# Sums of squares of two tiles at a time in a fused attention and feed-forward kernel

**Trace summary.** One profiled execution on the slowest core, in us unless ns is written; L12 is line 12 of the kernel. 1 busy time (PEld: TensorE's weight loads), 2 busy tenths in 40 slices (PEclk: granted clock), 3 DMA queues, 4 the chain that ended last, 5 costly groups with the idle time before them and its releaser, 6 DMA issues.

```text
span 1298.0 us, 20753 instructions; the slowest of 8 cores (1294.3 to 1298.0 us)
## 1 busy us (share of the span) xinstructions
PE 1263.2 (97%) x6700; PEld 579.8 (45%) x6700; DVE 699.3 (54%) x1445; ACT 670.8 (52%) x1056; POOL 311.5 (24%) x264
## 2 busy tenths in 40 slices
PE   5999999999999999999999999999999999999998
PEld 2444444444444444444444444445544444444454
DVE  2236555643444566234755673597426634745885
ACT  2233126543210367436853794576448747954774
POOL 0124443567744337230205200001100000010010
PEclk9999999999999999999999999999999999999999
DMA  8965755888864346876507259215875010494024
GB/s 260 191 199 142 234 163 147 236 236 226 318 225 123 123 115 219 248 178 263 194 1 266 69 127 198 55 66 163 228 210 179 1 65 1 109 190 91 1 98 163
DMA packets 71672, 205.21 MB, mean 158 GB/s; under 512 B 9400, under 2 KB 18184, under 8 KB 67472
## 3 DMA queue, kind: packets, MB, share of 16 engines
q1 hardware_dynamic: 46448, 124.91, 30.0%
q0 software_dynamic: 24832, 78.78, 24.8%
q10 hardware_dynamic: 288, 0.20, 0.1%
HBM read 175.65 MB, written 46.17 MB: 171 GB/s over the span
## 4 chain that ended last, share of the span: by engine, by line
PE 83%; DVE 4%; ACT 4%; DMA 3%; issue 3%; POOL 3%; SPq 1%; DVEq 0%; ACTq 0%; POOLq 0%
PE ps L588 23%; PE ps L603 17%; PE ps L466 9%; PE ps L492 8%; PE ps L454 8%; PE ps L625 6%; PE ps L520 6%; POOL POOLT L1329 1%; DMA POOLT<-wq 1%; DMA POOLT<-sc_t 1%; PE ps L393 1%; PE ps L556 1%; PE ps L442 1%; PE ps L631 1%; PE ps L633 1%
## 5 line engine op out<-in xcount | busy, mean ns | idle before, releaser
L588 PE MATMUL ps<-POOLT 128*128 128x512 bf16 x1536 | 343.0, 379 | 0.0
L588 PEld LDWEIGHTS ps<-POOLT 128*128 128x128 bf16 x1536 | 146.2, 98 | 180.3 <-issue 10.9
L603 PE MATMUL ps<-POOLT 128*128 128x512 bf16 x1024 | 223.7, 379 | 0.0
L1190 ACT ACTIVATE POOLT<-ps,SM 128x512 bf16<-128x512 f32 x192 | 131.2, 683 | 139.9 <-PE ps L588 139.6
L1130 ACT ACTIVATE POOLT<-POOLT,CF 128x512 bf16<-128x512 bf16 x192 | 154.7, 807 | 42.1 <-DVE POOLT L872 41.5
L896 DVE TENSOR_TENSOR POOLT<-POOLT 128x512 bf16<-128x512 bf16 x192 | 88.1, 459 | 158.0 <-ACT POOLT L1190 157.6
L603 PEld LDWEIGHTS ps<-POOLT 128*128 128x128 bf16 x1024 | 99.9, 98 | 120.8 <-issue 0.9
L872 DVE TENSOR_TENSOR POOLT<-POOLT 128x512 bf16<-128x512 bf16 x192 | 131.5, 685 | 29.1 <-ACT POOLT L1148 29.1
L908 DVE SCALAR_TENSOR_TENSOR POOLT<-ps,SM,POOLT 128x512 f32<-128x512 f32 x128 | 95.7, 748 | 59.8 <-PE ps L603 59.8
L520 PE MATMUL ps<-POOLT 128*128 128x512 bf16 (+3 forms) x640 | 125.4, 351 | 0.0
L625 PE MATMUL ps<-POOLT 128*128 128x512 bf16 x512 | 121.0, 379 | 2.6 <-ACT POOLT L1168 2.6
(11 more groups left out here) (130 smaller groups left out, 1313.9 us busy)
## 6 DMA issues: line engine op xcount, KB each, us to landing
POOLT<-qw_t SPq DMA_DIRECT2D x48, 512.0 KB, 4.9
POOLT<-sc_t SPq DMA_DIRECT2D x48, 512.0 KB, 6.0
POOLT<-weffs SPq DMA_DIRECT2D x24, 1024.0 KB, 8.9
POOLT<-xt SPq DMA_DIRECT2D x16, 1024.0 KB, 10.6
x1s<-POOLT POOLq DMA_DIRECT2D x16, 1024.0 KB, 8.0
POOLT<-x1s SPq DMA_DIRECT2D x8, 2048.0 KB, 10.2
POOLT<-x1s POOLq DMA_DIRECT2D x8, 2048.0 KB, 15.0
out<-POOLT POOLq DMA_DIRECT2D x28, 512.0 KB, 3.4
```

The costliest lines, as they stand in the source:

```text
L588: m = e.matmul(ps[b], FW[0][c][:, o * 128:(o + 1) * 128], FHB[t][c], start=c == 0, stop=c == EC - 1)
L603: m = e.matmul(ps[b], FW[1][c][:, o * 128:(o + 1) * 128], FY[t][c], start=c == 0, stop=c == EC - 1)
L1190: e.activation(FY[t][o], bank["y1", g, n, t, o], AF.Identity, bias=fbc(wt, o), scale=1.0).then_inc(a_y, 1)
```

**Timings so far.**

| what | value |
|---|---|
| three timed runs | 1302.21, 1411.47 and 1447.27 us (median 1411.47) |
| profiled execution, its own time | 1299.8 us |
| its span, slowest of 8 cores | 1298.0 us (others from 1294.3) |
| TensorE matmul busy | 1263.2 us, 97% |
| VectorE, ScalarE, GpSimd busy | 699.3 (54%), 670.8 (52%), 311.5 us (24%) |
| chain that ended last | TensorE 83%; first linear's matmuls (L588) 23%, second's (L603) 17% |
| granted TensorE clock, mean by core | 0.994 to 0.997 |

**Reference program.**

```python
x = L0_attn_X                                    # 16 sequences, 2048 tokens, 1024 features, f32
x = _layernorm(x + attention(x))                 # q, k, v; softmax over queries; causal
h = x
for blk in range(3):
    y = _qlora_linear(h, ...)                    # dequantised 1024x1024 weights plus rank 32
    y = _layernorm(y, ln_gamma[blk], ln_beta[blk])
    y = jax.nn.gelu(y, approximate=False)
    h = _qlora_linear(y, ...) + h
x = _layernorm(x + h)
```

**Modification.** Squares go into a ring of 18 buffers (10 of them in memory that attention no longer uses). TensorE visits them at j = 17 and 33 alone, each time for all 16 squares of two tiles, with a bank for each tile. The copies of the sums, the splits, joins, roots and gelus are placed anew: the joins, roots and gelus one group later.

```diff
-F_SQ = (*(A_P2 + 1024 + s * 256 for s in range(5)), *(A_X + s * 256 for s in range(3)))
+F_SQ = (*(A_P2 + 1024 + s * 256 for s in range(5)), *(A_X + s * 256 for s in range(3)),
+        *(A_R + s * 256 for s in range(8)), A_RS, A_RS + 256)
...
-        while left and j >= 16 * (left[0] // 16) + 21:      # gelu_places
+        while left and j >= 16 * (left[0] // 16) + 22:
...
+        n_sq = lambda g, n, t, o: (n_y1(g, n, t, o) - 1) % len(FSQ)
...
             def stat(g, n, j):                              # TensorE
-                if j % 8 in (1, 5) and j > 1:
-                    t, half = (j - 2) // 8, (j - 2) % 8 // 4
-                    if half == 0:
-                        stat_bank[t] = take("stat", g, n, t)
-                    w.wait_ge(v_sq, n_y1(g, n, t, 4 * half + 3))
-                    for i in range(4):
-                        m = e.matmul(ps[stat_bank[t]][32 * i:32 * i + 32, :], two_b,
-                                     FSQ[4 * half + i], start=half == 0, stop=half == 1)
+                if j in (17, 33):
+                    t0 = 2 * (j // 32)
+                    bks = [take("stat", g, n, t) for t in (t0, t0 + 1)]
+                    w.wait_ge(v_sq, n_y1(g, n, t0 + 1, 7))
+                    for t, b in zip((t0, t0 + 1), bks):
+                        for o in range(EC):
+                            q = 32 * (o % 4)
+                            m = e.matmul(ps[b][q:q + 32, :], two_b, FSQ[n_sq(g, n, t, o)],
+                                         start=o < 4, stop=o > 3)
                     m.then_inc(pe_stat, 1)
-                    if half == 1:
-                        give(stat_bank[t], v_sj, n_t(g, n, t))
-                if j in (19, 20, 35, 36):                   # joins
-                    t = 2 * (j // 32) + (j - 19) % 16
+                    for t, b in zip((t0, t0 + 1), bks):
+                        give(b, v_sj, n_t(g, n, t))
+                if j in (20, 21, 36, 37):
+                    t = 2 * (j // 32) + (j - 20) % 16
...
                     w.wait_ge(a_y, m0)                      # VectorE, first linear
-                    if m0 > 8:
-                        w.wait_ge(pe_stat, (m0 - 9) // 4 + 1)
+                    if m0 > 18:
+                        w.wait_ge(pe_stat, (m0 - 19) // 16 + 1)
                     else:
                         w.wait_ge(pe_pv, 64)
-                    e.tensor_tensor(FSQ[o], FY[t][o], FY[t][o], ALU.mult).then_inc(v_sq, 1)
-                    if o == 2 and t > 0:
-                        split_sums(g, n, t - 1)
+                        if m0 > 8:
+                            w.wait_ge(dma_x1[1], 64)
+                        if m0 > 16:
+                            w.wait_ge(v_piece, 8)
+                    e.tensor_tensor(FSQ[n_sq(g, n, t, o)], FY[t][o], FY[t][o], ALU.mult).then_inc(v_sq, 1)
+                    if j in (18, 19):
+                        split_sums(g, n, j - 18)
...
-                    if j % 8 == 1 and t > 0:                # ScalarE, first linear
-                        sums(g, n, t - 1)
-                    if j == 20:
+                    if j in (17, 18):
+                        sums(g, n, j - 17)
+                    if j == 21:
                         rstd(g, n, (0, 1))
```

More of the change, by code:

```diff
@@ L544, in tensor_program @@
                     pv_chunk(seq, ic)
-            stat_bank = {}
             def stat(g, n, j):
-                if j % 8 in (1, 5) and j > 1:
-                    t, half = (j - 2) // 8, (j - 2) % 8 // 4
-                    if half == 0:
-                        stat_bank[t] = take("stat", g, n, t)
-                    w.wait_ge(v_sq, n_y1(g, n, t, 4 * half + 3))
-                    for i in range(4):
-                        m = e.matmul(ps[stat_bank[t]][32 * i:32 * i + 32, :], two_b,
-                                     FSQ[4 * half + i], start=half == 0, stop=half == 1)
+                if j in (17, 33):
[7 more added lines that the diff above has]
+                                         start=o < 4, stop=o > 3)
                     m.then_inc(pe_stat, 1)
-                    if half == 1:
-                        give(stat_bank[t], v_sj, n_t(g, n, t))
-                if j in (19, 20, 35, 36):
-                    t = 2 * (j // 32) + (j - 19) % 16
+                    for t, b in zip((t0, t0 + 1), bks):
+                        give(b, v_sj, n_t(g, n, t))
+                if j in (20, 21, 36, 37):
+                    t = 2 * (j // 32) + (j - 20) % 16
                     b = take("join", g, n, t)
@@ L608, in second_linear @@
                         background(ffn0 + 64 * n + 32 + j)
-                    if j < 5:
+                    if j < 6:
                         stat(g, n, 32 + j)
@@ L911, in second_linear @@
                         background(ffn0 + 64 * n + 32 + j)
-                    if j == 2:
-                        split_sums(g, n, 3)
+                    if j in (2, 3):
+                        split_sums(g, n, j)
             steps = [0]
@@ L943, in last_linear @@
                                        bank["y3", g, t, ts, h]).then_inc(v_bn, 1)
-                            if j == 2:
-                                split_sums(g, 2, 3)
+                            if j in (2, 3):
+                                split_sums(g, 2, j)
                             if h == 1:
@@ L1134, in sums @@
                 nth = n_t(g, n, t)
-                w.wait_ge(pe_stat, 2 * nth)
+                w.wait_ge(pe_stat, (nth + 1) // 2)
                 w.wait_ge(v_sj, nth - 1)
@@ L1215, in second_linear @@
                         background(ffn0 + 64 * n + 32 + j)
-                    if j == 1:
-                        sums(g, n, 3)
-                    if j == 4:
+                    if j in (1, 2):
+                        sums(g, n, j + 1)
+                    if j == 5:
                         rstd(g, n, (2, 3))
@@ L1232, in last_linear @@
                                 out(g, j - 4)
-                            if j == 1:
-                                sums(g, 2, 3)
+                            if j in (1, 2):
+                                sums(g, 2, j + 1)
                         if last:
```

**Effect.** Run time stayed within half a per cent, up by 0.37%.

The changed kernel took 1305.6 us (median), the kernel before 1301.59 us; the ratio is 1.0037, 95% interval 1.0027 to 1.0048. Medians include executions in which one die ran slower; the ratios leave those out.

What follows compares the result with a forecast made beforehand. TensorE was taken to bound the FFN. Cheaper visits save 7.3 us and most of 2.2 us of waits for squares goes, so from 1299.8 us it expected 1292 us, between 1285 and 1302.

Steps and rivals of the forecast that it cites:

- within 2% of before: Whole kernel: the forecast's middle case, a time within 2% of the kernel before; chance 0.93, against 0.03 faster and 0.04 slower.
- The price of a visit: TensorE in the FFN: 48 visits at 0.42 us become 12 at 1.07 us, 20.2 to 12.8 us, 7.3 us less.
- waits for squares: TensorE in the FFN: the 2.2 us it waited for squares should mostly go with the visits that vanish.
- 3.3 us of slack takes it: FFN: roots and gelus move 1.73 us later; tile 0's last gelu ends 3.3 us before the second linear, so no wait.
- Two banks held together ... leave ScalarE idle where it had idle time anyway: ScalarE in the FFN: two banks held together and sums' second copy awaiting the first split cost only existing idle time.
- The way to the other side: Strongest route to slower: late joins or gelus stall TensorE a group after 12 visits, 21 us less 7, about 1313 us.

**Why the prediction was wrong.**

**The main cause.** The change is slower because it delays the late half of block 2: the sums, joins, roots and gelus of tiles 2 and 3, which stand in the last linear of each sequence, where TensorE then waits 6 us for a bank. The two last linears each became 8.0 us longer (71.9 to 79.9 and 71.2 to 79.2 us), 16.0 us together, which ate the 11.1 us gained in the rest of the FFN. With the late half of block 2 alone put back to its old places, they took 72.1 and 71.4 us, and the kernel was faster than before, 1292.89 us against 1299.44 us (ratio 0.9951). The time stayed within 2% of before, as held likely, but on the other side of it.

**The price of a visit was right.** A visit is one stop of TensorE between the linear's groups to sum squares. The forecast had 16 sums in one visit at 0.20 + 4 x 0.216 = 1.07 us in place of 0.42 us for four; the trace after shows 0.98 us and 0.09 us ahead of it, 1.07 us. By these prices the 10 visits outside the last linears save 46 x 0.42 - 10 x 1.07 = 8.6 us against the 46 of before, and 1.8 us of waits for squares went (2.3 to 0.5 us, means over the cores); 11.1 us were measured there, so about 0.7 us of the gain is not accounted for. The forecast put the 0.20 us down to the change to the narrow matrix and back; no run here shows what it is made of, only that it is the same for 4 and for 16 sums. The Trainium skill (TensorEngine Tiling (Array Packing), Key Properties) says that changing the tiling mode drains the engine, and the trace agrees as far as a fixed price a visit goes.

**The step that failed: "3.3 us of slack takes it".** The forecast held that roots and gelus could come a group (1.73 us) later without a wait. It read this from the slack of tile 0's gelu ahead of a second linear and let it stand for all places to which roots and gelus moved. In that stage it was right: the delay left 1.1 us, and nothing waited. In the last linear the slack was of another kind and size. TensorE's group 6 there reuses the bank of tile 2's join, and in the kernel before it started 0.6 us after the log that frees it; after the change it waited 5.95 us for that log. The whole trace showed a warning: the only waits in the FFN for ScalarE, 1.3 us in each last linear, stand at group 8. The forecast did not look there.

**One group later became 6 us, because the roots went behind a gelu.** ScalarE ran in the program's order here: it idled 5.07 us ahead of a gelu, although the joins that the roots read had ended 3.0 us before that gelu began. At group 4 the roots stood ahead of that group's gelu, at group 5 behind it; and the gelu waits for a product that VectorE makes after 2.8 us of small operations for the final norm. With only this moved in the kernel before, TensorE waited 4.84 us for the log and the kernel took 1314.57 us (ratio 1.0096). With the roots still late but the product ahead of the small operations, the wait fell from 5.95 to 3.13 us. So the price of moving an instruction by a group was not a group's 1.73 us, but what stood between the old place and the new one on two engines.

**"Two banks held together ... leave ScalarE idle where it had idle time anyway" missed the rotation.** The forecast counted only ScalarE's time. The program hands banks out in the order in which they are given back, so a join that takes its bank a group later changes which bank the later groups meet. With the roots alone put back, group 7 met the bank that ScalarE's output frees, waited 4.2 us, and the kernel took 1303.15 us (ratio 1.0015). With tile 3's join's bank also taken earlier, that wait was gone, a wait of 2.23 us for a split appeared at group 5, and the last linears fell from 78.2 and 77.4 to 75.2 and 74.2 us. So the rotation is the second cause.

**The way to the other side was named, but mis-sized.** The forecast's way to a slower kernel had joins or gelus too late after each of 12 visits, one group each, 21 us, about 1313 us in all. It was 2 of the 12, at 8 us each, with the root and not the gelu as the late one. It was held unlikely on the strength of the one stage that had been read.

**What to carry to other kernels.**

Moving work later on an engine that runs in the program's order cost, here, what it then stood behind; read that from the trace at every place to which the instruction moves, above all in the stages that differ from the others. Where buffers rotate in a fixed order, an added or delayed take changes the partner of every later one, so list the takes around the tightest place before and after the change. When a wait is removed and the time hardly falls, look for the next wait within a few groups of it.

**What the runs showed of the hardware that was not expected.**

Most of TensorE's long waits cost more than their own length, and not in step with it. After 1.23 us of idleness eight matmuls took 1.89 us, as at full rate. After 2.23 us (with the roots put back and both joins' banks taken together) they took 3.45 us, and their group 1.6 us more than the usual 2.17 us. After 4.84 us (the kernel before with the roots behind the gelu) they took 3.57 us, their group 2.05 us more and the next one 0.5 us more. After 5.95 us (the change itself) the group took 1.8 us more. The granted clock shows the reason: in the stretch right behind the wait of 2.23 us it was 0.51, and 0.50 behind the one of 5.95 us, where it had been 1.00 before the wait and was 1.00 again one group later; behind the wait of 1.23 us it was 1.00.

```profile
865.80:869.00 3.20, 3.20 (x8) 1.07 (x9) 2.23 (x12) 0.23 (x1) 0.00 (x0) 0.51 0.02 5
...
875.50:877.10 1.60, 1.60 (x8) 0.78 (x8) 0.97 (x7) 1.60 (x4) 0.58 (x1) 1.00 0.00 0
```

A granted clock of 0.50 is the lower of the clock's two levels, 1.2 GHz, and 1.00 the higher, 2.4 GHz. The Trainium skill (TensorE: Matmul & The Clock Gate, What's actually happening) describes a gate that lets the array run at one of these two levels, by how busy it has been; the trace agrees.
